# A decoder layer on one core: plain fp32 products replaced by fp32r passes of high and low parts, LayerNorm on another engine, another order of turns

**Profiler page.** The page is one execution under the profiler, slowest core; times in us unless marked ns, Lnnn a source line. Parts: engine busy times, 40 slices in busy tenths (PEclk is TensorE's granted clock), DMA queues, the critical chain, the costliest instruction groups (busy, mean ns, idle before and its releaser), DMA issues.

```text
span 997.4 us, 22252 instructions
## 1 busy us (share of the span) xinstructions
PE 950.3 (95%) x7840; PEld 934.4 (94%) x7840; DVE 874.8 (88%) x2388; ACT 404.3 (41%) x1102; POOL 520.3 (52%) x702
## 2 busy tenths in 40 slices
PE   5588999999999999999999999999999999999897
PEld 3577999999999999999999999999999999999886
DVE  2488899999999999999999999999999999999883
ACT  2434344334344443434444343444444344443231
POOL 4056555455456555545654554565455456545540
PEclk9899999999999999999999999999999999999999
DMA  6410100111110011111001111100111110000000
GB/s 157 150 54 27 28 13 26 38 38 38 37 36 10 26 36 36 36 36 36 12 24 36 36 36 36 36 15 22 36 36 36 36 36 18 19 11 11 11 23 22
DMA packets 42050, 35.24 MB, mean 35 GB/s; under 512 B 12936, under 2 KB 41760, under 8 KB 42016
## 3 DMA queue, kind: packets, MB, share of 16 engines
q1 hardware_dynamic: 42016, 34.79, 11.3%
HBM read 26.39 MB, written 8.39 MB: 35 GB/s over the span
## 4 chain that ended last, share of the span: by engine, by line
PE 87%; DVE 7%; SPq 2%; DMA 1%; issue 1%; POOL 1%; ACT 0%; POOLq 0%; DVEq 0%; ACTq 0%
PE pH L724 17%; PE pH L742 17%; PE pV L495 9%; PE pA L495 8%; PE pB L495 7%; PE pC L495 5%; PE pD L495 4%; PE pH L727 3%; PE pE L495 2%; PE pB L614 2%; PE pB L618 2%; PE pB L578 1%; PE pD L578 1%; PE pC L578 1%; PE pE L578 1%; SPq L292 1%
## 5 line engine op out<-in xcount | busy, mean ns | idle before, releaser
L424 POOL TENSOR_TENSOR ve<-mv,eps_xattn 128x2 f32<-128x2 f32 x96 | 19.2, 200 | 287.1 <-DVE mv L979 287.1
L426 POOL TENSOR_TENSOR rstd<-ve,half 128x2 f32<-128x2 f32 x192 | 144.7, 754 | 15.0
L975 DVE BATCH_NORM_STATS2 st<-work 128x6 f32<-128x256 f32 x384 | 144.6, 418 | 6.6
L724 PE MATMUL pH<-x2T_hi,w_hi 128*128 128x256 f32 x512 | 149.0, 291 | 0.9 <-DVE work L1155 0.9
L742 PE MATMUL pH<-w_hi,hid_hi 128*128 128x256 f32 x512 | 147.0, 287 | 0.0
L742 PE MATMUL pH<-w_lo,hid_hi 128*128 128x256 f32 x512 | 144.4, 282 | 0.0
L742 PE MATMUL pH<-w_hi,hid_lo 128*128 128x256 f32 x512 | 144.3, 282 | 0.0
L724 PE MATMUL pH<-x2T_lo,w_hi 128*128 128x256 f32 x512 | 143.1, 280 | 0.0
L724 PE MATMUL pH<-x2T_hi,w_lo 128*128 128x256 f32 x512 | 142.9, 279 | 0.0
L986 DVE TENSOR_SCALAR work<-work,mv,rstd 128x256 f32<-128x256 f32 x256 | 122.3, 519 | 3.3 <-POOL rstd L426 2.3
L897 ACT ACTIVATE hid_hi<-pH 128x512 fp32r<-128x512 f32 x128 | 76.3, 596 | 109.8 <-PE pH L727 109.8
(11 more groups left out here) (212 smaller groups left out, 2970.1 us busy)
## 6 DMA issues: line engine op xcount, KB each, us to landing
x_sb<-in_x SPq DMA_DIRECT2D x32, 256.0 KB, 2.7
xT_sb<-in_xT SPq DMA_DIRECT2D x32, 256.0 KB, 2.9
out<-work SPq DMA_DIRECT2D x32, 256.0 KB, 2.2
ctx_sb<-in_ctxT SPq DMA_DIRECT2D x32, 120.0 KB, 3.0
work<-in_w1T SPq DMA_DIRECT2D x1, 1024.0 KB, 11.9
work<-in_w2T SPq DMA_DIRECT2D x1, 1024.0 KB, 14.4
work<-in_basisT SPq DMA_DIRECT2D x1, 256.0 KB, 3.9
work<-in_WqT SPq DMA_DIRECT2D x1, 256.0 KB, 5.0
```

The lines of the kernel that those rows point to most:

```text
L426: pool.tensor_tensor(rstd[k][:, :], ve[k][:, :], half[:, :], ALU.pow).then_inc(s_rstd[k], 1)
L724: pe.matmul(pH[f % 2][:, cols(n, S)], lhs, rhs, start=(m == 0), stop=False)
L975: t = dve.bn_stats(st[k][:, c, :], src[:, c, :])
```

**Old kernel.**

| | before |
|---|---|
| time, median of 3 (lowest, highest) | 998.04 us (996.43, 998.17) |
| profiled execution: time, span | 999.11 us, 997.4 us |
| granted TensorE clock over the span | 0.994 |
| TensorE matmul busy | 950.3 us, 95%, 7840 records |
| VectorE, GpSimd, ScalarE busy | 874.8 us (88%), 520.3 us (52%), 404.3 us (41%) |
| TensorE busy in 0 to 50 us, 50 to 100 us, 100 to 200 us | 27.05, 41.12, 98.23 us |
| TensorE busy in 900 to 950 us, 950 to 997.4 us | 45.44, 38.51 us |
| the chain that ended last | TensorE 87%, VectorE 7% |

**Computes.**

```python
# 1. linear attention with a decay, then LayerNorm
q, k, v = x @ q_w, x @ k_w, x @ v_w              # 64 channels each, w = basis @ coeffs.T
scores = (q @ k.T) * decay_weights               # decay**(s-t-1) where s > t, otherwise 0
x = layernorm(x + (scores @ v) @ o_w.T * out_scale)
# 2. causal self-attention, cross-attention over 120 context tokens, a 256x256 layer with relu
a = softmax(mask((x @ Wq) @ (x @ Wk).T / 16)) @ (x @ Wv) + x
h = LN(a) * gamma + beta
c = softmax((h @ Wcq) @ (ctx @ Wck).T / 16) @ (ctx @ Wcv) + h
h = LN(c) * gamma + beta
out = LN(relu(h @ W1 + b1) + h) * gamma + beta
x = layernorm(x + relu(out))
# 3. feed-forward of 16 blocks of 64, of which a router keeps the best 4 for each token
prob = softmax(x @ router_w.T + router_b);  mask = top 4 of 16
hid = relu(where(mask, x @ w1.T + b1, 0))        # 256 -> 1024
x = layernorm(x + hid @ w2.T + b2)               # 1024 -> 256
```

**Modification.** All seven plain fp32 products become fp32r passes of high and low parts. q/k/v take 14 passes; for the scores the high and low part of q lie one above the other on the 128 partitions, so that two passes (high and low part of k) hold all terms, and the retrieval has both parts of v side by side in one operand. Cross-attention scores and context keys take 12 passes each, the first causal rows 6, the logits 8 (both parts of the router's weights as 32 columns). More parts have to be made: high parts on ScalarE, low parts of q, k, the scores, `hT`, the context keys and the second half of `G` on VectorE, low parts of x and v on GpSimd. The normalising pass of all six LayerNorms moves from VectorE to ScalarE as scale and bias, and GpSimd computes the bias in two more small operations. The router's mask goes through one transpose of both halves; relu(1 + struck) on ScalarE makes it, and the two VectorE operations behind the top 8 go. Buffers are shared in another way, loads at the start are in another order with single rows in place of doubled ones, the low parts of w1 and w2 are made on GpSimd, and the lists of turns are new on all engines. The core of the diff (a program's blank lines are left out):

```diff
 TURN = {
     "tensor": [
-        ("qkv", 0), ("zt", 2), ("g", 1), ("mt", 4), ("cs", 2), ("sc", 0), ("h0", 4), ("cpt", 2),
-        ("s", 1), ("cpv", 2), ("ret", 0), ("v", 1), ("h1", 4), ("pt", 1), ("h2", 4), ("out1", 0),
-        ("x2t", 3), ("z3t", 2), ("pv", 1), ("h3", 4), ("ctx", 0), ("w1", 2), ("y0", 4), ("lg", 3),
-        ("x1t", 0), ("y1", 4),
+        ("w1", 4), ("lg", 5), ("y0", 6), ("x1t", 2), ("zt", 3), ("y1", 6), ("qkv", 1), ("g", 2), ("cs", 3),
+        ("mt", 5), ("h0", 5), ("sc", 1), ("s", 2), ("cpt", 3), ("h1", 5), ("cpv", 3), ("v", 2), ("ret", 1),
+        ("pt", 2), ("x2t", 4), ("h2", 5), ("out1", 1), ("ctx", 1), ("pv", 2), ("z3t", 3), ("h3", 5),
     ],
...
             def norm_scale(k, b, eps):
                 after(pool, s_mv[k], b + 1)
-                pool.tensor_tensor(ve[k][:, :], mv[k][:, :, 1], eps[:, :], ALU.add).then_inc(s_ve[k], 1)
-                after(pool, s_ve[k], b + 1)
-                pool.tensor_tensor(rstd[k][:, :], ve[k][:, :], half[:, :], ALU.pow).then_inc(s_rstd[k], 1)
+                pool.tensor_tensor(ve[k][:, :], mv[k][:, :, 1], eps[:, :], ALU.add).then_inc(s_norm[k], 1)
+                after(pool, s_norm[k], b * NORM + 1)
+                pool.tensor_tensor(rstd[k][:, :], ve[k][:, :], half[:, :], ALU.pow).then_inc(s_norm[k], 1)
+                after(pool, s_norm[k], b * NORM + 2)
+                pool.tensor_tensor(scaled[k][:, :], mv[k][:, :, 0], rstd[k][:, :], ALU.mult).then_inc(s_norm[k], 1)
+                after(pool, s_norm[k], b * NORM + 3)
+                pool.tensor_tensor(shift[k][:, :], scaled[k][:, :], minus[:, :], ALU.mult).then_inc(s_norm[k], 1)
...
+            def xs(b, par):
+                after(pool, s["xh"], b + 1)
+                pool.tensor_tensor(x_lo[:, :, :], xT_sb[par][:, :, :], x_hi[:, :, :].bitcast(F32), ALU.subtract)\
+                    .then_inc(s["xl"], 1)
+            def sc(b, par):
+                after(pool, s["vh"], b + 1)
+                pool.tensor_tensor(v_both[:, :, CH:2 * CH], v_f[:, :, :], v_both[:, :, 0:CH].bitcast(F32), ALU.subtract)\
+                    .then_inc(s["vl"], 1)
...
             def qkv(b, par):
-                ready(pe, b, ("rounded", ROUNDED["qkv_w"]))
-                pe.wait_ge(s_xT[par], loads(b, par))
+                ready(pe, b, ("rest", REST["qkv_lo"]))
+                after(pe, s["xl"], b + 1)
                 after(pe, s["x1p"], b)
-                product(pA[:, 0:S], [(qkv_w[:, k, 0:2 * CH], xT_sb[par][:, k, :]) for k in range(KC)])
-                for c in range(TC):
-                    mm = product(pA[:, S + CH * c:S + CH * c + CH],
-                                 [(xT_sb[par][:, k, cols(c)], qkv_w[:, k, 2 * CH:3 * CH]) for k in range(KC)])
+                terms = []
+                for k in range(KC):
+                    terms += split(qkv_w[:, k, 0:QV], qkv_w[:, k, QL:QL + QV], x_hi[:, k, :], x_lo[:, k, :])
+                product(pA[:, 0:S], terms)
+                for c in range(TC):
+                    at = S + QV * c
+                    for k in range(KC):
+                        pe.matmul(pA[:, at:at + QV], x_hi[:, k, cols(c)], qkv_w[:, k, QV:QL], start=(k == 0),
+                                  stop=False)
+                        mm = pe.matmul(pA[:, at:at + CH], x_lo[:, k, cols(c)], qkv_w[:, k, QV:QV + CH], start=False,
+                                       stop=(k == KC - 1))
                 mm.then_inc(s["qkv_mm"], 1)
             def sc(b, par):
-                after(pe, s["v"], b + 1)
-                product(pA[:, 0:256], [(kT[:, P:S], qT[:, :])])
-                product(pA[:, 256:384], [(kT[:, 0:P], qT[:, 0:P])]).then_inc(s["sc_mm"], 1)
+                after(pe, s["qk"], b + 1)
+                product(pA[:, 0:256], [(k_hi[:, P:S], q_both[:, :]), (k_lo[:, P:S], q_both[:, :])])
+                product(pA[:, 256:384], [(k_hi[:, 0:P], q_both[:, 0:P]), (k_lo[:, 0:P], q_both[:, 0:P])])\
+                    .then_inc(s["sc_mm"], 1)
             def ret_(b, par):
-                after(pe, s["dsc"], b + 1)
-                pe.matmul(pA[:, 0:S], v_sb[:, 1, :], dsc[:, 0:256], start=True, stop=False)
-                pe.matmul(pA[:, 0:P], v_sb[:, 0, :], dsc[:, 256:384], start=False, stop=True)\
+                after(pe, s["vl"], b + 1)
+                after(pe, s["dscl"], b + 1)
+                pe.matmul(pA[:, 0:S], v_both[:, 1, :], dsc_hi[:, 0:256], start=True, stop=False)
+                pe.matmul(pA[:, 0:S], v_both[:, 1, :], dsc_lo[:, 0:256], start=False, stop=False)
+                pe.matmul(pA[:, 0:P], v_both[:, 0, :], dsc_hi[:, 256:384], start=False, stop=False)
+                pe.matmul(pA[:, 0:P], v_both[:, 0, :], dsc_lo[:, 256:384], start=False, stop=True)\
                     .then_inc(s["ret_mm"], 1)
...
-                for k in range(KC):
-                    mm = pe.matmul(pB[:, 256:384], G[:, k, :], x1T[:, k, :], start=False, stop=(k == KC - 1))
+                first = scores(slice(0, P), slice(0, P))
+                for n, (lhs, rhs) in enumerate(first):
+                    mm = pe.matmul(pB[:, 256:384], lhs, rhs, start=False, stop=(n == len(first) - 1))
...
-                after(pe, s["hT"], b + 1)
-                after(pe, s["Vc"], b + 1)
-                for c in range(TC):
-                    mm = product(pC[:, SC * c:SC * c + SC],
-                                 [(hT[:, k, cols(c)], N_sb[par][:, k, :]) for k in range(KC)])
+                after(pe, s["hTl"], b + 1)
+                after(pe, s["Vcl"], b + 1)
+                for c in range(TC):
+                    terms = []
+                    for k in range(KC):
+                        terms += split(hT_hi[:, k, cols(c)], hT_lo[:, k, cols(c)], N_hi[par][:, k, :], N_lo[par][:, k, :])
+                    mm = product(pC[:, SC * c:SC * c + SC], terms)
...
             def lg(b, par):
-                if isinstance(b, int) and b == 0:
-                    pe.wait_ge(loaded["rows"], 16 * (5 * TC + 1))
+                ready(pe, b, ("rest", REST["rw_lo"]))
                 after(pe, s["x2Tl"], b + 1)
-                for c in range(TC):
-                    mm = product(pE[:, NBLK * c:NBLK * c + NBLK],
-                                 [(x2T[:, k, cols(c)], rw_sb[:, k, :]) for k in range(KC)])
+                for c in range(TC):
+                    at = 2 * NBLK * c
+                    for k in range(KC):
+                        pe.matmul(pE[:, at:at + 2 * NBLK], x2T_hi[par][:, k, cols(c)], rw_both[:, k, :],
+                                  start=(k == 0), stop=False)
+                        mm = pe.matmul(pE[:, at:at + NBLK], x2T_lo[par][:, k, cols(c)], rw_both[:, k, 0:NBLK],
+                                       start=False, stop=(k == KC - 1))
                 mm.then_inc(s["lg_mm"], 1)
             def mt(b, par):
-                ready(pe, b, ("fills", 10))
-                after(pe, s["nmask"], b + 1)
-                for c in range(TC):
-                    mm = pe.transpose(pE[:, cols(c)], nmask[:, c, :], ident[:, :])
-                mm.then_inc(s["mt_mm"], 1)
+                ready(pe, b, ("fills", 9))
+                after(pe, s["struck"], b + 1)
+                pe.transpose(pE[:, 0:P], struck[:, :], ident[:, :]).then_inc(s["mt_mm"], 1)
...
             def qkv(b, par):
                 after(act, s["qkv_mm"], b + 1)
-                ready(act, b, ("fills", 6))
-                act.activation(qT[0:CH, :], pA[0:CH, 0:S], ACT.Copy)
-                act.activation(kT[0:CH, :], pA[CH:2 * CH, 0:S], ACT.Copy)
-                act.activation(v_sb[:, :, 0:CH], pA[:, S:S + TC * CH].rearrange("p (t c) -> p t c", t=TC), ACT.Copy)\
-                    .then_inc(s["v"], 1)
+                ready(act, b, ("fills", 4))
+                act.activation(q_both[0:CH, :], pA[0:CH, 0:S], ACT.Copy)
+                act.activation(k_hi[CH:2 * CH, :], pA[CH:2 * CH, 0:S], ACT.Copy)
+                act.activation(k_hi[0:CH, :], pA[CH:2 * CH, 0:S], ACT.Copy)
+                act.activation(v_f[:, :, :], values(pA)[:, :, CH:2 * CH], ACT.Copy).then_inc(s["v"], 1)
+            def vs(b, par):
+                copy(v_both[:, :, 0:CH], v_f[:, :, :], s["qk"], b + 1, s["vh"])
+            def sc(b, par):
+                copy(dsc_hi[:, :], dsc[:, :], s["dsc"], b + 1, s["dsch"])
+            def xs(b, par):
+                act.wait_ge(s_xT[par], loads(b, par))
+                after(act, s["qkv_mm"], b)
+                act.activation(flat(x_hi), flat(xT_sb[par]), ACT.Copy).then_inc(s["xh"], 1)
             def ret_(b, par):
-                copy(ret[0:CH, :], pA[0:CH, 0:S], s["ret_mm"], b + 1, s["ret"])
+                after(act, s["ret_mm"], b + 1)
+                act.activation(ret_sums[:, :], pA[:, 0:S], ACT.Copy)
+                act.activation(ret_split[0:CH, :], pA[0:CH, 0:S], ACT.Copy).then_inc(s["ret"], 1)
...
+            def normed(k, dst, src, b):
+                after(act, s_norm[k], b * NORM + NORM)
+                for c in range(TC):
```

(109 more changed lines are left out.)

307 lines of the change are left out of this document (156 added, 151 removed), and 14 rows, old and new, of the table TURN.

**Forecast.** The prediction took TensorE as the bound: 2.1 us less a sequence (1.7 from products and transpose, 0.4 from changes of kind) makes 27.0 us, 67 us over 32, with filling and draining left at 65 us; predicted 931 us, range 915 to 955.

**Effect.** Change in run time: +4.2%.

The kernel after takes 1038.45 us (median, 1037.23 to 1043.58) against 997.25 us before in the same measurement: ratio 1.0423, 95% interval 1.0386 to 1.0460. It is slower; the forecast was 931 us.

A forecast was written before the change was run, and what follows sets the result against it.

The forecast's parts named there:

- That TensorE is the bound in the middle of the kernel: Middle of the kernel: TensorE busy 300 of 300 us at full clock, 29.1 us a sequence, 932 us over 32.
- The load of the others: Per sequence: VectorE falls from 27.1 to about 23 us, ScalarE rises to about 20, GpSimd to about 20, all under 27.
- The price of a narrow pass, 0.06 us: TensorE: an fp32r pass of 128 columns costs 0.06 us, one of 256 costs 0.12; used to size the new passes.
- The eight touched groups: TensorE's changed products and the mask's transposes, q/k/v to causal rows: together 1.7 us less a sequence.
- The price of a plain product: TensorE: a plain record costs about 0.11 us for up to 128 columns and 0.21 for 256.
- 0.4 us less for changes between kinds of pass: TensorE: first fp32r pass behind another kind costs 0.20 us, not 0.12; about five of these go, 0.4 us saved.
- Filling left at 65 us: Filling and draining the pipeline stay at 65 us, as a sequence's path still takes about five turns.
- The strongest way to the other side: ScalarE, between statistics and transpose in every LayerNorm, holds TensorE up: 3 us a turn, 1025 us; slower was given 0.04.

**Why the prediction was wrong.**

The kernel became slower, 1038.45 against 997.25 us, and the main cause is on TensorE itself: in a run of narrow fp32r passes (at most 128 moving columns) with 128 stationary columns each costs 0.11 us however few columns it moves, as long as the load of its weights takes. A product of 120 moving columns therefore costs 0.33 us in three passes, where a plain fp32 `matmul` takes 0.21 us. With the cross-attention scores and the context keys alone put back to plain fp32, and everything else of the change kept, the kernel took 1006.91 us: 31.5 of the 41 us.

1. **That TensorE is the bound in the middle of the kernel: right.** Before and after it has 300 of 300 us busy at full clock from 200 to 500 us, and the turn, from the same record to the same one in the next round of the loop, followed its list of passes but for one wait of 0.21 us: 29.05 us before, 29.73 us after. The load of the others was forecast well too: VectorE 23.6 us a turn against about 23, ScalarE 19.8 and GpSimd 20.4 against about 20 each.

2. **The price of a narrow pass, 0.06 us: wrong, and the step that failed.** It was read from one pair of starts right behind a pass of 256 columns, from 512.97 to 513.03 us; the row behind them already stood 0.11 us later:
```profile
512.85 0.28 PE L614 MATMUL pB<-x1T_hi,G_lo 128*128 128x256 f32 x1
512.97 0.22 PE L615 MATMUL pB<-causal_r,ident_r 128*128 128x128 f32 x1
513.03 0.28 PE L616 MATMUL pB<-causal_r,ident_r 128*128 128x128 f32 x1
513.14 0.66 PE L618 MATMUL pB<-x1T,G 128*128 128x128 f32 x4
```
   This fits the weight load as the floor: while a pass of 256 columns runs, the next weights are loaded, and a narrow pass is too short for that. So the narrow pass right behind a wide one takes 0.06 us and each further one 0.11 us, in the cross-attention scores after the change too. Cutting the passes of the cross-attention scores into two of 60 moving columns left each at 0.11 us and took the kernel to 1084.11 us. Cutting them into two of 64 stationary columns brought each to 0.06 us, with the turn 0.13 us longer (that run left out the scores of half of the tokens). The Trainium skill, page "TensorE: Matmul & The Clock Gate", section "LDWEIGHTS (loading the stationary operand)", gives the load as P / 1.2 ns with P the columns of the stationary operand, not the contraction; as an estimate from that formula it is 107 ns for 128 columns and 53 ns for 64. The traces agree: 0.11 and 0.06 us. So logits, causal rows, cross scores, context keys and half of q/k/v were mis-sized. The eight touched groups were forecast at 1.7 us less a turn and came out 0.44 us more. Most of the miss is here: 1.14 us at the two cross products (0.26 less forecast, 0.88 more measured), about 0.3 each at the logits, the causal rows and q/k/v.

3. **The price of a plain product was right, but not why it is cheap when narrow.** A plain matmul costs 0.43 us with 256 moving columns and 0.21 us with 128, 120, 64 or 16 (two records each). The Trainium skill, page "FP8 and Floating Point Precision", section "TensorE Precision Notes", has true fp32 as four passes through the array. The 0.43 us are near it: four fp32r passes of 256 columns would take 0.47 us. At 128 columns and fewer the two loads of 0.11 us (an estimate from the fp32r loads; the trace has two weight loads for each plain `matmul`) would fill the 0.21 us by themselves, and that 16 columns cost as much as 128 fits this. So plain fp32 would have its passes for the price of two loads, and the split has three passes for the price of three. This account of plain fp32 is inferred, no run changed its weight columns; measured is that three passes win at 256 columns (0.35 against 0.43) and lose at 120 (0.33 against 0.21). The decayed scores and the retrieval won 0.17 us each, with two passes in place of three.

4. **0.4 us less for changes between kinds of pass: wrong.** Before, nine wide passes in a turn cost 0.20 us instead of 0.12. After, seven do, and three more cost 0.14 to 0.17 us, behind a narrow pass. Against the 0.12 us of the other wide passes that is 0.72 us before and 0.67 us after, so 0.05 us were gained and not 0.4.

5. **Filling left at 65 us: wrong.** The first output product of the feed-forward begins 19.3 us later (120.5 to 139.8 us). With the decayed attention in plain fp32 and its part-making operations out, on top of the two cross products, it begins at 125.6 us, against 135.1 us with the two cross products plain. So the split of the decayed attention costs some 9.5 us there. All of it arises ahead of the causal attention, whose first product then begins 10.4 us earlier (34.2 against 44.6 us); already the first q/k/v product begins 6.7 us earlier (12.0 against 18.7 us), since it need not wait for the low part of x behind GpSimd's constants. But from that first causal product to the first output product it is 80.2 us before and 96.8 us after, 90.5 us with the cross products plain and 91.4 us with the decayed attention plain too. The cross products explain 6.3 us of it; 10 to 11 us remain with what all these runs kept: LayerNorm on ScalarE with two more operations on GpSimd, the new order, the other low parts, and a lower granted clock between 60 and 120 us (0.86 after, 0.92 and 0.94 in the two runs, 1.00 before). These were not separated, and here ScalarE or the order may well have held TensorE up.

6. **The strongest way to the other side, ScalarE holding TensorE up for 3 us a turn: near in its time, 1025 us, but by luck.** In the middle the turn grew by 0.68 us and not by 3, and TensorE's only wait there is one of 0.2 us in each turn, until ScalarE has made the router's mask; none is for LayerNorm. With the normalising passes back on VectorE the kernel took 1170.65 us, but that run made a new wait of 2.3 us a turn and so decides nothing. With the transpose of the mask one group earlier the turn fell by 0.21 us, yet the kernel only to 1035.77 us, inside the uncertainty. While the pipeline fills, this way to the other side stays open (point 5).

The turn's 0.68 us are then: +0.88 for the two cross products by the run, +0.25 for the causal rows, 0 for the logits, +0.21 for the mask's wait by the run, -0.17 for the transpose, and -0.52 for q/k/v, decayed scores and retrieval (-0.62 by the run, whose kernel has plain forms there), together 0.65. The 0.68 us make 18.7 us of the difference between the profiled spans (38.0 us), the filling 19.3 us. The two cross products stand in both: putting them back gave about 24 us behind the filling (27.5 turns of 0.88) and 4.7 us within it.

**What to carry to other kernels.**

Price a matmul as the larger of its weight load (here 0.11 us for 128 stationary columns in fp32r, 0.06 for 64) and its moving columns (0.12 us for 256), and take the price from the middle of a run of equal passes, never from one pair of starts behind another kind. Splitting an fp32 product into three fp32r passes pays where 256 columns move (0.35 against 0.43 us) and costs where 120 do (0.33 against 0.21 us); between those two sizes nothing was measured. Two combined passes (both parts of one operand in one matmul) won 0.17 us on a product of 256 and 128 columns (0.58 to 0.41). An operation added to make parts can also be paid at the start, where no other sequence hides it: here the decayed attention's parts cost some 9.5 us.

**What was not expected of the hardware.**

- A stream of fp32r passes with 128 stationary columns runs at 0.11 us a pass for 16, 32, 60, 120 and 128 moving columns, and at 0.12 us for 256. With 64 stationary columns it runs at 0.06 us for 120.
- TensorE's record reads busy in 300 of 300 us even where it stands for 0.2 us in each turn for the mask, since the modelled lengths of 0.28 us bridge the gap; it shows from start to start, and as a wait in the rows of the weight loads (3.9 us in 20 turns).
- A pause of some 2.3 us in each turn, with LayerNorm put on VectorE, was followed by a granted clock of 0.96 between 200 and 500 us, and the turn grew by 4.1 us, more than the pause itself. In one turn the pause ended at 525.6 us, and the clock was 0.72 from 526 to 528 us, 0.50 from 528 to 530 us and 1.00 again from 532 us.
